# Four-layer GNN on one core: edge groups of three layers taken in pairs, with four gather buffers and eight table buffers

### Which function is being tuned?

```python
e1, e0 = h1[edge_src], h0[edge_src]                  # node rows gathered per edge
w  = silu(edge_features @ W_fc1 / sqrt(12)) @ W_fc2 / sqrt(100)   # 12 -> 100 -> 192
m0a = w0 * e0 * y0
m0b = w3 * einsum('eui,ei->eu', e1, y1) / sqrt(3)
m1a = (w1 * e0)[:, :, None] * y1[:, None, :]
m1b = w2[:, :, None] * (e1 * y0[:, :, None])
ns = segment_sum(concat(m0a, m0b), edge_dst, N)
nv = segment_sum(concat(m1a, m1b), edge_dst, N)
```

### What was edited?

In layers 1, 2 and 4 a pass of the loop now takes eight groups, with eight buffers for table rows and four for gathered rows (some placed in free space of the accumulator). TensorE takes the groups by pairs in each stage. Transposes are made four groups ahead and weights two groups ahead (three and one before). The transposed features of both groups of a pair lie in one PSUM bank, and the hidden layer of layers 1 and 2 still has one bank. ScalarE's order follows the pairs. GpSimd waits for a sum only ahead of the first group of a pair, and its gathers wait for the messages of the group four steps before instead of two. In layers 1 and 2, 200 groups carry a scatter (196 before). Layer 3 keeps its code.

```diff
-        GB = [take(G * D).rearrange("p (t f) -> p t f", t=G) for _ in range(2)]
+        TS = [WK[:, u * G * RA:(u + 1) * G * RA] for u in range(8)]
+        GB = [[t.rearrange("p (t f) -> p t f", t=G) for t in gb + (ga, ga, [], g3)[l]] for l in range(4)]
...
+        psP = bank(5)
+        psQ = bank(4).bitcast(BF16)
...
                 def follow(i, u):
-                    eng.wait_ge(e.A, i * 4 + (u + 2))
+                    eng.wait_ge(e.A, i * 8 + (u + 1))
...
-                    eng.wait_ge(e.M, i * 4 + (u + 3))
+                    eng.wait_ge(e.M, i * 8 + (u + 1))
...
-                        for u in range(4):
-                            follow(i, u)
+                        for u in range(8):
                             scatter(i, u)
                             gather(i, u)
...
+                def edge_f1(i, u, d):
+                    g, q = u + d, (u + d) % 2
+
+                    eng.wait_ge(e.E, i * 8 + (g - q + 2 if l == 3 else g + 1))
+                    if not (isinstance(i, int) and g - (q if l == 3 else 0) == 0):
+                        eng.wait_ge(e.S, i * 8 + (g - q if l == 3 else g))
...
-                    for u in range(4):
-                        edge_f2(i, u, 1)
-                        edge_f1(i, u, 2)
-                        edge_a(i, u)
-                        edge_t(i, u, 3)
+                        for u in (0, 2, 4, 6):
+                            edge_f1(i, u, 2)
+                            edge_f1(i, u + 1, 2)
+                            edge_f2(i, u, 2)
+                            edge_a(i, u)
+                            tfeat(i, u, 4)
+                            tfeat(i, u + 1, 4)
+                            edge_f2(i, u + 1, 2)
+                            edge_a(i, u + 1)
...
-                    for u in range(4):
-                        edge_n(i, u)
-                        edge_e(i, u, 2)
-                        edge_s(i, u, 2)
+                        for u in (0, 2, 4, 6):
+                            edge_e(i, u, 2)
+                            edge_e(i, u + 1, 2)
+                            if l == 3:
+                                edge_n(i, u)
+                            edge_s(i, u, 2)
+                            edge_s(i, u + 1, 2)
+                            if l < 2:
+                                edge_n(i, u)
+                            edge_n(i, u + 1)
```

More of the change, by code:

```diff
@@ L31 @@
 NCHA = EC // CHA
[L34 to L37, removed]
+SB0, SB1 = 102, 140
+NT0 = 25
+SLOOP = NT0 * 8
+NMIN, NMAX = (NT0 + 1, 50), (31, NG // 4 - 1)
 assert SB0 + 2 * SLOOP + 2 * SB1 == EC and EC % CHA == 0
@@ L182, in program @@
         TT = [take(G * RB) for _ in range(4)]
-        GB = [take(G * D).rearrange("p (t f) -> p t f", t=G) for _ in range(2)]
-        ET = [take(GE) for _ in range(2)]
-        HH = [take(GE) for _ in range(2)]
+        TS = [WK[:, u * G * RA:(u + 1) * G * RA] for u in range(8)]
+        gb = [take(G * D) for _ in range(2)]
+        ET = [take(GE // 2) for _ in range(2)]
+        HR = take(3 * GE + 2 * G * 32)
+        HH = [[HR[:, i * w:(i + 1) * w] for i in range(2)] for w in (GE, GE, GE // 2, GE // 2)]
+        g3 = [HR[:, GE + i * G * D:GE + (i + 1) * G * D] for i in range(2)]
+        ga = [ACC[:, NB * 3 * BN + i * G * D:NB * 3 * BN + (i + 1) * G * D] for i in range(2)]
+        GB = [[t.rearrange("p (t f) -> p t f", t=G) for t in gb + (ga, ga, [], g3)[l]] for l in range(4)]
         OH = [take(G * BN).rearrange("p (t f) -> p t f", t=G) for _ in range(2)]
@@ L188, in program @@
         tq = [take(G * 32).rearrange("p (t f) -> p t f", t=G) for _ in range(2)]
-        tu = [take(G * 32).rearrange("p (t f) -> p t f", t=G) for _ in range(2)]
         ty = [take(G * 64).rearrange("p (t f) -> p t f", t=G) for _ in range(1)] * 2
-        tt_ = [take(G * 64).rearrange("p (t f) -> p t f", t=G) for _ in range(1)] * 2
+        tt0 = take(G * 64)
         tp = [take(G * 96).rearrange("p (t c f) -> p t c f", t=G, c=3) for _ in range(1)] * 2
@@ L198, in program @@
         XR = twf[:, 576:624].rearrange("p (t f) -> p t f", t=G)
+        txf = tx.rearrange("p t c f -> p (t c f)")
+        tuf = [HR[:, 3 * GE:3 * GE + 2 * G * 32], txf[:, 0:2 * G * 32]]
+        TU = [[tuf[k][:, i * G * 32:(i + 1) * G * 32].rearrange("p (t f) -> p t f", t=G) for i in range(2)]
+              for k in (0, 0, 0, 1)]
+        tt1 = [HR[:, 2 * GE:2 * GE + G * 64], ACC[:, NB * 3 * BN + EARLY * D:NB * 3 * BN + EARLY * D + G * 64]]
+        TW = [[t.rearrange("p (t f) -> p t f", t=G) for t in (tt0, x)] for x in (tt1[0], tt1[0], tt0, tt1[1])]
         SL = [tx.rearrange("p t c f -> p (t c f)")[:, u * RB:(u + 2) * RB] for u in range(4)]
@@ L228, in program @@
         psHH = [bank(4)[:, 0:256], bank(5)[:, 256:512]]
+        psP = bank(5)
+        psQ = bank(4).bitcast(BF16)
+        psPH = [[bank(4)[:, 256:512], bank(5)[:, 256:512]], [bank(5)[:, 0:256], bank(4)[:, 256:512]]]
         psA = [bank(6), bank(7)]
@@ L233, in program @@
         nT, nR = [bank(4), bank(5)], [bank(6), bank(7)]
-        s_key, s_x, s_ld, s_w, s_ws, s_sh = (sem(n) for n in ("s_key", "s_x", "s_ld", "s_w", "s_ws", "s_sh"))
+        s_key, s_x, s_w, s_ws, s_sh = (sem(n) for n in ("s_key", "s_x", "s_w", "s_ws", "s_sh"))
         s_g, s_gm = sem("s_g"), sem("s_gm")
@@ L262, in __init__ @@
                 self.L = [sem(f"e{l}_L{i}") for i in range(4)]
-                self.G = [sem(f"e{l}_G{i}") for i in range(2)]
+                self.G = [sem(f"e{l}_G{i}") for i in range(2 if l == 2 else 4)]
                 self.H = [sem(f"e{l}_H{i}") for i in range(2)] if l == 2 else None
@@ L447, in _ @@
                         eng.wait_ge(s_hd[x], all_stored(l)[x])
-                    for u in range(4):
+                    for u in range(8):
                         slot(0, u)
                     with eng.Fori(1, NT0) as i:
-                        for u in range(4):
+                        for u in range(8):
                             load(i, u)
-                            if SBU[u]:
-                                slot(i, u)
+                            slot(i, u)
                 if l == 3:
-                    for u in range(4):
+                    for u in range(8):
                         load(0, u)
@@ L461, in _ @@
                         eng.wait_ge(s_hd[x], all_stored(3)[x])
-                    with eng.Fori(0, EARLY) as i:
-                        for u in range(4):
+                    with eng.Fori(0, EARLY // 2) as i:
+                        for u in range(8):
                             load(i + 1, u)
[L465 to L468, removed]
+                            if u % 4 == 3:
+                                eng.dma_start(SKE[:, bass.ds(i * 2 + u // 4, 1), :],
+                                              SC[bass.ds(i * (2 * BN) + u // 4 * BN, BN), 0:160]
+                                              .rearrange("(j p) d -> p j d", j=1)).then_inc(s_ske, 16)
+                with eng.Fori((NT0, NT0, 0, EARLY // 2 + 1)[l], n) as i:
+                    for u in range(U):
                         load(i, u)
                 for u in range(4):
-                    eng.wait_ge(e.L[u], n * 16 + 16)
+                    load(n, u)
+                for u in range(4):
+                    eng.wait_ge(e.L[u], n * 16 + 16 if l == 2 else n * 32 + (32 if u < 2 else 0))
                 eng.sem_inc(s_sep, 1)
@@ L618, in follow, with gather, gather_b @@
                 def follow(i, u):
-                    eng.wait_ge(e.A, i * 4 + (u + 2))
+                    eng.wait_ge(e.A, i * 8 + (u + 1))
                     eng.sem_inc(s_sep, 1)
-                def gather(i, u):
+                def gather(i, u, first=False):
+                    idx = TS[u].rearrange("p (t f) -> p t f", t=G)
+                    eng.wait_ge(e.L[u // 2], i * 32 + 32)
+                    eng.wait_ge(e.M, i * 8 + (u + 1))
+                    eng.sem_inc(s_sep, 1)
+                    if first:
+                        follow(i, u)
+                    for t in range(G):
+                        eng.indirect_dma_start(
+                            out=GB[l][u % 4][:, t, :], out_offset=None, in_=HT[:, :],
+                            in_offset=bass.IndirectOffsetOnAxis(ap=idx[:, t, vc:vc + 1].bitcast(I32), axis=0))\
+                           .then_inc(e.G[u % 4], 16)
+                def gather_b(i, u):
                     idx = TT[u][:, 0:G * R].rearrange("p (t f) -> p t f", t=G)
@@ L628, in gather @@
                         eng.indirect_dma_start(
-                            out=GB[u % 2][:, t, :], out_offset=None, in_=HT[:, :],
+                            out=GB[2][u % 2][:, t, :], out_offset=None, in_=HT[:, :],
                             in_offset=bass.IndirectOffsetOnAxis(ap=idx[:, t, vc:vc + 1].bitcast(I32), axis=0))\
-                           .then_inc(e.H[u % 2] if l == 2 and t == G - 1 else e.G[u % 2], 16)
+                           .then_inc(e.H[u % 2] if t == G - 1 else e.G[u % 2], 16)
```

(146 more changed lines are left out.)

129 lines of the change are left out of this document (67 added, 62 removed).

### What did one profiled run look like?

One profiled execution on the slowest core, in us unless ns is written; L12 is line 12 of the kernel. 1 busy time (PEld: TensorE's weight loads), 2 busy tenths in 40 slices (PEclk: granted clock), 3 DMA queues, 4 the chain that ended last, 5 costly groups with the idle time before them and its releaser, 6 DMA issues. The chain is left out here.

```text
span 7888.5 us, 149128 instructions
## 1 busy us (share of the span) xinstructions
PE 5440.2 (69%) x37177; PEld 4676.3 (59%) x37177; DVE 4807.0 (61%) x14397; ACT 3755.6 (48%) x12787; POOL 4169.0 (53%) x4257
## 2 busy tenths in 40 slices
PE   0166776776736777777775588888888766676776
PEld 0046666666635666666664367676666655565665
DVE  9545555555625555555553268787777556666665
ACT  0035555555523545555553245555555455666554
POOL 1446666666662666666665335555455145555553
PEclk9998888888867888888887789999998879989888
DMA  4312222222221222222222122222222222222222
GB/s 131 107 46 58 58 58 58 58 58 58 58 59 42 58 57 58 58 58 58 58 58 56 53 62 67 65 65 63 61 67 61 59 62 61 62 61 62 60 59 56
DMA packets 599535, 487.65 MB, mean 62 GB/s; under 512 B 303215, under 2 KB 526953, under 8 KB 599195
## 3 DMA queue, kind: packets, MB, share of 16 engines
q0 software_dynamic: 189232, 317.11, 15.4%
q1 hardware_dynamic: 383156, 151.87, 8.2%
q10 hardware_dynamic: 27063, 17.73, 0.7%
HBM read 410.36 MB, written 75.56 MB: 62 GB/s over the span
## 5 line engine op out<-in xcount | busy, mean ns | idle before, releaser
L628 POOL DMA_INDIRECT WK<-HT,WK x3328 | 3247.7, 976 | 2078.9 <-issue 1346.1
L854 PE MATMUL PS<-WK 128*128 128x123 f32 (+1 forms) x21632 | 3146.0, 313 | 2.9 <-issue 1.6
L854 PEld LDWEIGHTS PS<-WK 128*128 128x128 f32 (+1 forms) x21632 | 2994.1, 224 | 213.2 <-issue 179.1
L1027 ACT ACTIVATE WK<-WK 128x64 f32<-128x64 f32 x9984 | 2473.9, 334 | 344.4 <-DVE WK L1451 230.1
L1407 DVE TENSOR_TENSOR ACC<-ACC,PS 128x369 f32 (+1 forms) x832 | 475.6, 572 | 1873.5 <-remote 1549.6
L545 POOL DMA_INDIRECT TB<-WK x782 | 823.8, 1053 | 1183.8 <-remote 530.8
L995 ACT ACTIVATE WK<-PS 72x512 bf16<-72x512 bf16 (+1 forms) x420 | 248.5, 592 | 1187.6 <-remote 1036.3
L820 PE MATMUL PS<-WK,FB 72*100 72x512 bf16 (+1 forms) x420 | 187.3, 446 | 904.7 <-ACT WK L995 839.1
L837 PE MATMUL PS<-F,WK 100*128 100x192 f32 x3344 | 655.4, 339 | 11.3 <-issue 11.3
L820 PEld LDWEIGHTS PS<-WK,FB 72*100 72x100 bf16 (+1 forms) x420 | 53.4, 127 | 1015.7 <-issue 1015.7
L837 PEld LDWEIGHTS PS<-F,WK 100*128 100x128 f32 x3344 | 541.9, 193 | 35.6 <-issue 17.0
(11 more groups left out here) (214 smaller groups left out, 6260.5 us busy)
## 6 DMA issues: line engine op xcount, KB each, us to landing
WK<-HT,WK POOLq DMA_INDIRECT x3328
WK<-TA SPq DMA_DIRECT2D x636, 72.0 KB
WK<-TB SPq DMA_DIRECT2D x212, 144.0 KB
WK<-in_ea SPq DMA_DIRECT2D x23, 612.0 KB
TA<-WK POOLq DMA_DIRECT2D x23, 612.0 KB, 5.7
WK<-in_eb SPq DMA_DIRECT2D x392, 32.0 KB
TB<-WK POOLq DMA_INDIRECT x782
WK<-in_eb SPq DMA_DIRECT2D x24, 512.0 KB
```

Source lines behind the costliest of these rows:

```text
L628: eng.indirect_dma_start(out=GB[u % 2][:, t, :], out_offset=None, in_=HT[:, :], in_offset=bass.IndirectOffsetOnAxis(ap=idx[:, t, vc:vc + 1 ...
L854: m = eng.matmul(psA[q][0:ch, k * BN:(k + 1) * BN], ms[:, t, k * ch:(k + 1) * ch], OH[q][:, t, :], start=(t == 0), stop=(t == G - 1))
L1027: m = eng.activation(m4[:, t, 96 + vb * c:160 + vb * c], tt_[q][:, t, :], ACT.Copy, scale=tb[:, t, y1 + c:y1 + c + 1])
```

### How fast was the old version?

| what | value |
|---|---|
| median of three runs | 7903.74 us (7889.72 to 7950.02) |
| profiled execution | 7890.31 us, span 7888.5 us |
| TensorE matmul busy | 5440.2 us, 69% |
| VectorE busy | 4807.0 us, 61% |
| GpSimd busy | 4169.0 us, 53% |
| ScalarE busy | 3755.6 us, 48% |
| granted TensorE clock, mean | 0.871 |

### What happened to the run time?

The kernel now needs 9.1% more time.

The kernel became slower: 8603.69 us against 7887.61 us, medians of ten runs each on one chip, a ratio of 1.0907 (95% interval 1.0877 to 1.0936), 716 us more.

A forecast was written before the change was run, and what follows sets the result against it. It took a loop of waits through ScalarE's copy as the bound, GpSimd's issues as next limit: 1.7 us over 416 groups and 1.6 over 208, about 1040 us; somewhat under half, 450, gave 7450 us, range 7080 to 7860.

The forecast's parts named there:

- four gather buffers let GpSimd run ahead: Layers 1, 2 and 4: with both copies made during the previous pair, this takes ScalarE's turn out of the path.
- 6.5 us of issues a group against a step of 8.2: Layers 1 and 2: GpSimd's issues as next limit, saving 1.7 us over 416 groups; about 1040 us with layer 4.
- 450: Layers 1, 2 and 4: expected saving in us, somewhat under half of the about 1040 us at GpSimd's limit.
- TensorE's idle 2 us a group as ScalarE's turn on the transposed features: Before the hidden layer's matmul: TensorE waits for ScalarE's copy, 839 us in layers 1 and 2, 395 us in layer 4.
- The doubt that was right in kind and wrong in reason: VectorE's 3.3 us a group wait for a recorded-as-ended sum: part of TensorE's idle time is probably matmul still running.
- The rival named for slower: TensorE already full, plus silu's wait in layers 1 and 2: 8030 us; slower by over 1% had chance 0.10.
- the wait for silu: Layers 1 and 2: with one hidden-layer bank, the second matmul waits for the first's silu; 0.3 us a group, 125 us.

### Why was the prediction wrong?

The forecast was 7450 us, faster; the change made the kernel 9% slower, 8603.69 against 7887.61 us. The experiments ran on two other chips, where the kernel before took 7709 and 7713 us.

**Main cause.** Most of the loss comes from letting GpSimd issue for two groups without waiting for a sum in between. With nothing undone but GpSimd's waits (for a sum ahead of every group and for messages two groups back, as before) the changed kernel took 7857 us instead of 8377, 1.020 of the kernel before instead of 1.086. The other way round, the old kernel with GpSimd's runs of two groups in layers 1 and 2 alone took 8243 us, 1.070 of its own time. While GpSimd issues indirect DMAs one behind the other, some of TensorE's finished products come late to the engines that wait for them. Before, a run had five issues in layers 1 and 2, about 6 us, and from 1000 to 2000 us 118 of 122 sums came over 1 us late, 2.9 us at the median. With the change a run has ten issues, 12.4 us (1513.03 to 1525.39 in the trace). Most sums then come less late than before, but the last one of every pass of eight groups comes over 10 us late in layer 1, 2.1 us after the tenth issue. The pair of groups with such a hold takes some 25 us instead of 16.4, which is nearly all that layer 1 loses. With the old waits GpSimd stops after five issues if the sum has not come, and no sum of that stretch is over 4.4 us late.

**Second cause.** In layers 1 and 2 ScalarE writes the first group's m1a messages behind two silus, and the second silu waits for a matmul that waits for the first, since the hidden layer has one bank. The first sum of a pair stands behind all of it. Moving the messages ahead took 228 us off the changed kernel by one execution, and 248 us when GpSimd was already paced; with both undone the ratio is 0.988 (0.984 to 0.991).

**The step that failed: "four gather buffers let GpSimd run ahead", taken as a gain.** The sum took GpSimd's freedom to run ahead as removing a limit, 6.5 us of issues a group against a step of 8.2, and put the price of it at nothing. But the step was not held by GpSimd's data: in the kernel before, VectorE waited for gathered rows only 5.1 us in 1000. GpSimd acted by the time in which it issues, and running ahead cost 519 us of the changed kernel's 8377. What was left when this and ScalarE's order were put back, the pairs and the buffers, took 104 us off a kernel of 7713 us, where the forecast had 450.

**The reading behind it: TensorE's idle 2 us a group as ScalarE's turn on the transposed features.** The profile puts that idle time down to ScalarE's copy, and the forecast took the copy's place in the order as the cause. In the trace of the kernel before, layer 4, the copy had itself been waiting for TensorE (timeline, rows of other work left out):

```profile
6901.43 1.18 POOL L628 DMA_INDIRECT WK<-HT,WK  x1 [2.05 <-remote]
...
6901.51 2.94 PE L854 MATMUL PS<-WK 128*128 128x123 f32 x24
...
6904.37 0.30 PE L809 MATMUL PS<-identb,WK 128*64 128x128 bf16 x4
...
6905.44 0.95 POOL L628 DMA_INDIRECT WK<-HT,WK  x1 [0.30 <-issue]
6907.43 0.54 DVE L1407 TENSOR_TENSOR ACC<-ACC,PS 128x369 f32 x1 [2.06 <-remote]
6907.46 0.38 ACT L999 ACTIVATE WK<-PS 128x256 bf16<-128x256 bf16 x1 [1.72 <-remote]
```

The sum is recorded until 6904.45 and the transposes until 6904.67; VectorE and ScalarE both start at 6907.4, with nothing else to wait for, 1.0 us after GpSimd's run ended at 6906.39. This was the rule and not one case: in layer 1 from 1000 to 2000 us, 110 of the 118 late sums were added 1.0 to 1.5 us after GpSimd's last issue. The two engines that start together, both marked "remote", and GpSimd's run that ends just ahead of them stood in the timeline of the kernel before. The step was put down to ScalarE's turn, and ScalarE itself stood waiting for a product that came when GpSimd's run was over.

**The doubt that was right in kind and wrong in reason.** The forecast doubted the full gain because VectorE waited 3.3 us a group for a sum whose record had ended, and laid that to matmul still running, "which no order removes". GpSimd's order moves it: from 1000 to 2000 us the latest sum came 4.5 us late before and 10.9 us late with the longer runs. With one plain transfer in place of four gathers (a kernel that leaves out the choice of rows) the longest wait for silu's input was 3.2 us instead of 13.3, and the same pairs ran at 7052 us, 0.915 of the kernel before. There 140 sums of layer 1 were added 0.15 us after their recorded end at the median and 0.6 us at most, so matmul still running is not what makes the wait. The Trainium skill ("Perfetto Trace Analysis", section "Tensor Engine Instruction (MATMUL, LD_WEIGHTS)") says that the end of a TensorE record is estimated, not observed. The trace agrees that it is not the arrival, with a sum recorded until 1516.99 and added at 1527.55 us; but by those 140 sums the estimate is not off by microseconds.

**The rival named for slower** was a TensorE that is full, plus the wait for silu, 125 us. TensorE was not full: with plain transfers in place of the gathers, layer 4 goes from 7.3 to 5.1 us a group with the same matmuls. The wait for silu was not priced by itself. What was measured is the place of the messages behind both silus, 228 us by one execution and 248 us with GpSimd paced; the forecast did not name it.

**The clock follows.** After such a hold TensorE has been idle for up to 11 us. The granted clock of layer 1 fell from 0.87 to 0.74 with the change and stands at 0.85 with both parts undone. It is not what GpSimd's old waits give back: on the other chips the step of layer 1 fell from 9.4 to 8.4 us with GpSimd's old waits, while the clock went only from 0.71 to 0.74. How much of the rest is clock was not separated.

**What stays open.** The traces show that TensorE's products, and in some stretches its matmul records too, are late while GpSimd issues indirect DMAs, and when that ends. They don't show what the two share. It is not the bytes, since plain transfers moved as many, and not the pairs, since it came under the old order too. Whether the number of issues, their kind or the packets that they make decides was not separated. Why in the changed kernel the long hold falls on the last sum of a pass, and why other products come through in the middle of a run, stays open too. And every execution timed here has its granted clock on record; whether recording takes part in the delay, no run shows.

### What carries over to other kernels?

Before giving an engine more buffers so that it can run ahead, look in the timeline at what the others do while it issues: an engine that seems off the chain can hold it by its bursts, and a pacing wait that looks wasteful may be what keeps them short. When two engines wake at the same moment from waits marked "remote", and the records of what they wait for ended microseconds earlier, look for the third engine that has just stopped. Look also at the single slow step and not only at the mean: here one pair of four held most of a layer's loss. And in a change of many parts, undo them one at a time: here the whole cost 8.6%, and with two of its orders put back the same pairs and buffers were 1.2% faster than before.

### What did the runs show of the hardware?

A run of indirect DMAs from GpSimd delays TensorE's products. In the kernel before, with runs of five issues, 118 of 122 sums of a stretch of layer 1 came over 1 us late, 110 of these 1.0 to 1.5 us after the run's last issue. In the changed kernel, with runs of ten, 14 of 107 came 10.6 to 10.9 us late, all 2.1 to 2.2 us after the last issue, and the rest came through earlier, 40 of them 1.6 to 2.4 us late in the middle of a run. On a second chip the same kernel's long holds ended between 0.9 us before and 2.1 us after the end of the tenth issue, a few after the eighth or ninth.

Ten issues in a row took 12.4 us (some 0.95 us each and 0.30 us to the next). In the old kernel with such runs TensorE's matmul records went down to one in 1.4 us. SyncE slows too: in the changed kernel's hold from 1517 to 1527 us many of its instructions, register operations among them, start 0.70 us apart, and ahead of it, from 1511.1 to 1511.8 us, 0.02 to 0.25 us apart.

With one plain transfer of 512 rows in place of four indirect ones (0.57 us of GpSimd against 4 times 0.95) no sum of that stretch came over 0.6 us late, at a higher rate of bytes.
